# Last attention: rotated and latent channels of two heads in two slots, and scores as 64-row products in two row groups

**Profiler page.** The page is one execution under the profiler, slowest core; times in us unless marked ns, Lnnn a source line. Parts: engine busy times, 40 slices in busy tenths (PEclk is TensorE's granted clock), DMA queues, the critical chain, the costliest instruction groups (busy, mean ns, idle before and its releaser), DMA issues.

```text
span 786.4 us, 14578 instructions
## 1 busy us (share of the span) xinstructions
PE 676.0 (86%) x5052; PEld 560.2 (71%) x5052; DVE 601.8 (77%) x1657; ACT 480.0 (61%) x1203; POOL 413.6 (53%) x535
## 2 busy tenths in 40 slices
PE   4999979867899899799989898886868998989884
PEld 3887867644699556588877687765658888988752
DVE  6775379898757797987789989885658787777647
ACT  4553567749554597577766666654136888877710
POOL 3444757955400254245634775776711666655644
PEclk9999978989899999999999999999878999989988
DMA  8985013100200400291000110144442888787392
GB/s 326 305 279 201 2 56 98 65 1 1 44 1 1 192 10 1 84 366 50 1 1 10 53 61 23 62 153 140 132 158 87 269 270 277 250 259 247 107 376 99
DMA packets 47522, 100.63 MB, mean 128 GB/s; under 512 B 7349, under 2 KB 27782, under 8 KB 45940
## 3 DMA queue, kind: packets, MB, share of 16 engines
q1 hardware_dynamic: 40196, 82.46, 31.3%
q0 software_dynamic: 7248, 17.18, 6.0%
HBM read 60.17 MB, written 43.12 MB: 131 GB/s over the span
## 4 chain that ended last, share of the span: by engine, by line
PE 35%; DVE 33%; ACT 15%; POOL 6%; issue 6%; another core or an unknown queue 3%; DMA 1%; SPq 0%; DVEq 0%; POOLq 0%; ACTq 0%
PE bank L320 8%; PE bank L322 7%; PE bank L321 7%; DVE sc L2086 3%; DVE qf L2050 3%; PE bank L2676 3%; DVE qf L2045 2%; ACT p L2020 2%; DVE X L2491 1%; ACT w7h L2176 1%; ACT p L985 1%; ACT ye L2764 1%; PE bank L1966 1%; DVE st L346 1%
## 5 line engine op out<-in xcount | busy, mean ns | idle before, releaser
L2887 POOL DMA_INDIRECT rows_out<-ye,di x87 | 92.6, 1064 | 65.1 <-ACT ye L2764 44.0
L2124 POOL TENSOR_SCALAR p<-p,ri 128x256 f32<-128x256 f32 x128 | 73.9, 588 | 71.9 <-DVE ri L2080 71.2
L2020 ACT ACTIVATE p<-sc,mn 128x256 f32<-128x256 f32 x128 | 64.1, 502 | 37.7 <-DVE mn L2086 35.7
L2354 POOL DMA_INDIRECT slots_in<-row,si x64 | 65.9, 1030 | 20.6 <-issue 15.3
L320 PE MATMUL bank<-x7h,w7h 128*96 128x192 f32 x232 | 64.3, 277 | 10.0 <-DVE h L2831 6.7
L320 PE MATMUL bank<-w7h,h7h 96*128 96x256 f32 x164 | 51.4, 313 | 18.7 <-DVE h7l L2467 15.3
L321 PE MATMUL bank<-x7l,w7h 128*96 128x192 f32 x232 | 60.4, 261 | 0.0
L322 PE MATMUL bank<-x7h,w7l 128*96 128x192 f32 x232 | 60.2, 260 | 0.0
L360 POOL TENSOR_TENSOR rs<-ve,neghalf 128x2 f32<-128x2 f32 x32 | 23.2, 726 | 60.9 <-DVE ve L354 60.6
L1953 PE MATMUL bank<-ident,p 128*128 128x128 f32 x256 | 41.1, 284 | 14.2 <-POOL p L2124 13.7
L2181 DVE TENSOR_TENSOR w7l<-w7f,w7h 128x640 fp32r<-128x640 f32 x60 | 49.2, 820 | 3.9 <-issue 1.7
(11 more groups left out here) (448 smaller groups left out, 2582.5 us busy)
## 6 DMA issues: line engine op xcount, KB each, us to landing
w7f<-in_w SPq DMA_DIRECT2D x64, 320.0 KB
xe<-slots_in SPq DMA_DIRECT2D x29, 432.0 KB
slots_in<-zt SPq DMA_DIRECT2D x7, 1728.0 KB, 18.9
rows_out<-zt SPq DMA_DIRECT2D x8, 1024.0 KB, 10.6
rw<-rows_out SPq DMA_DIRECT2D x4, 2048.0 KB
w0raw<-in_w SPq DMA_DIRECT2D x3, 768.0 KB
wo<-in_w_o SPq DMA_DIRECT2D x1, 2048.0 KB
raw<-in_w SPq DMA_DIRECT2D x2, 704.0 KB
```

The costliest lines, as they stand in the source:

```text
L2020: a = A.activation(m.p6[k2 % 5][:, s, :], m.sc6[k2 % 3][:, s, :], ACT.Exp, bias=m.mn6[k2 % 5][:, s:s + 1], scale=-1.0, accum_out=m.su6[k2 ...
L2124: i = G.tensor_scalar(m.p6[j][:, s, :], m.p6[j][:, s, :], m.ri6[j][:, s:s + 1], 1.0, ALU.mult, ALU.mult)
L2354: G.indirect_dma_start(out=m.buf_in, out_offset=bass.IndirectOffsetOnAxis(ap=m.si7[:, t, j:j + 1], axis=0), in_=m.row7[:, t, :], in_offset ...
L2887: G.indirect_dma_start(out=m.buf_out, out_offset=bass.IndirectOffsetOnAxis(ap=m.di7[:, q:q + 1], axis=0), in_=m.ye7[q % NY][:], in_offset= ...
```

**Old kernel.**

| | us |
|---|---|
| median of 3 runs | 748.31 (747.05 to 748.66) |
| span of the profiled execution | 786.4 |
| PE busy in it | 676.0 |
| DVE busy | 601.8 |
| ACT busy | 480.0 |
| POOL busy | 413.6 |
| first to last `qs` of the last attention (32 pairs) | 322.94 to 510.6 |

**Computes.**

```
kv_c = kv @ W_kvc                      # 64 latent channels per key
q_c = q @ W_dq                         # 96 channels per query
q_nope = q_c @ W_uq; q_rope = _rope(q_c @ W_qr)
k_nope = kv_c @ W_uk; k_rope = _rope(kv_c @ W_kr)
scores = (q_nope . k_nope + q_rope . k_rope) / sqrt(192)
scores = where(key in window of the query, scores, NEG)
out = softmax(scores) @ (kv_c @ W_uv) @ W_o
```

**Change tried.**

- In `QW6`, slot 0 of a pair has the rotated columns of both heads (128), slot 1 the latent columns of both.
- `tensor_query`: bank 0 takes the rotated channels of both heads in its first half and the swapped ones in its second; bank 1 takes the latent channels of both. Nine matmuls as before. The last three wait in addition for `Ql` of the pair before.
- DVE multiplies `qs` and `qf` in 256 columns each and adds once, 128 rows. The latent channels go past this: ACT casts them from bank 1 to slot 1 of `Qh` and DVE takes their low part from bank 1. So ACT has two casts of 256 columns for one of 512, and DVE two low parts of 256 for one of 512.
- `tensor_score` runs at odd k alone, both halves at once: 24 matmuls of 64 rows, in turn on rows 0 to 63 into bank 2 (head 0) and on rows 64 to 127 into bank 3 (head 1). It waits until both halves of the pair before are masked.
- DVE: the first half's mask stands behind `Ql` at odd k, the second half's at the head of even k, ahead of `op6l`.
- The router's PE steps use bank 0. `cosa` is half as large and comes in two transfers. In `l3p` one copy and one subtraction of 1024 columns stand for two of 512 each.

```diff
@@ l3p
-        r, c = slice(4 * half, 4 * half + 4), slice(64 - 64 * s, 128 - 64 * s)
-        return src, by2h[:, r, s, c], by2l[:, r, s, c]
+        r, c = slice(4 * half, 4 * half + 4), slice(64 * s, 64 * s + 64)
+        return src, by2h[:, r, 1, c], by2l[:, r, 1, c]
...
-        for s in range(2):
-            A.copy(by2h[:, :, s, 64 * s:64 * s + 64], qr2[:, :, s, :]).then_inc(qrh.sem, 1)
+        A.copy(by2h[:, :, 0, :], qr2).then_inc(qrh.sem, 1)
@@ l3x, tensor_query
-        for s in range(2):
-            hd = 2 * p + s
-            out = B[0][:, s * 256:s * 256 + 256]
-            T.matmul(out, m.QWh[:, hd, :], m.qch[:, w], start=True, stop=False)
-            T.matmul(out, m.QWh[:, hd, :], m.qcl[:, w], start=False, stop=False)
-            T.matmul(out, m.QWl[:, hd, :], m.qch[:, w], start=False, stop=True)
         c = slice(p * 128, p * 128 + 128)
-        mm3(T, B[1][:, 0:256], m.QSh[:, c], m.QSl[:, c], m.qch[:, w], m.qcl[:, w], True, True).then_inc(qp.sem, 1)
...
+        mm3(T, B[0][:, 0:256], m.QWh[:, 2 * p, :], m.QWl[:, 2 * p, :], m.qch[:, w], m.qcl[:, w], True, True)
+        mm3(T, B[0][:, 256:512], m.QSh[:, c], m.QSl[:, c], m.qch[:, w], m.qcl[:, w], True, True).then_inc(qp.sem, 1)
+        if k:
+            T.wait_ge(*qll.at(k))
+        mm3(T, B[1][:, 0:256], m.QWh[:, 2 * p + 1, :], m.QWl[:, 2 * p + 1, :], m.qch[:, w], m.qcl[:, w], True,
+            True).then_inc(qlat.sem, 1)
+
+    def tensor_score(k):
...
+        T.wait_ge(*qll.at(k + 1))
+        T.wait_ge(*qrl.at(k + 1))
...
+            T.wait_ge(*mn.at(2 * k))
+        low, high = slice(0, 64), slice(64, 128)
+        rope = ((low, m.KAh, m.KAl), (high, m.KBh, m.KBl))
+        latent = ((low, m.KBh, m.KBl), (high, m.KAh, m.KAl))
+        Qh, Ql = m.Qh[k % 2], m.Ql[k % 2]
+        for q in range(2):
+            c = slice(q * 128, q * 128 + 128)
+            for j, heads in enumerate((rope, latent)):
+                for n in range(3):
+                    for s, (r, Kh, Kl) in enumerate(heads):
+                        i = T.matmul(B[2 + s][:, q * 256:q * 256 + 256], (Qh, Qh, Ql)[n][r, j, c], (Kh, Kl, Kh)[n][r, w],
+                                     start=(j == 0 and n == 0), stop=(j == 1 and n == 2))
         i.then_inc(sc.sem, 1)
@@ l3x, lists of the engines
-            if 3 <= k < 67:
-                tensor_score(k - 3)
+            if 3 <= k < 67 and k % 2:
+                tensor_score((k - 3) // 2)
...
     def scalar_query(q):
+        A.wait_ge(*qlat.at(q + 1))
+        A.copy(m.Qh[q % 2][:, 1, :], B[1][:, 0:256]).then_inc(qlh.sem, 1)
         A.wait_ge(*qa.at(q + 1))
-        A.copy(m.Qh[q % 2][:], m.qf[q % 2][:]).then_inc(qh.sem, 1)
+        A.copy(m.Qh[q % 2][:, 0, :], m.qf[q % 2][:]).then_inc(qrh.sem, 1)
...
-        V.tensor_tensor(m.qs[j][:], B[1][:, 0:256], m.sint[:], ALU.mult).then_inc(qs.sem, 1)
-        V.tensor_tensor(m.qf[j][:], B[0][:].rearrange("p (s n) -> p s n", s=2), m.cosa[:],
-                        ALU.mult).then_inc(qf.sem, 1)
+        V.tensor_tensor(m.qs[j][:], B[0][:, 256:512], m.sint[:], ALU.mult).then_inc(qs.sem, 1)
+        V.tensor_tensor(m.qf[j][:], B[0][:, 0:256], m.cosa[:], ALU.mult).then_inc(qf.sem, 1)
         V.wait_ge(*qf.at(q + 1))
-        for s in range(2):
-            half = slice(64 * s, 64 * s + 64)
-            v = V.tensor_tensor(m.qf[j][half, s, :], m.qf[j][half, s, :], m.qs[j][half, :], ALU.add)
-        v.then_inc(qa.sem, 1)
+        V.tensor_tensor(m.qf[j][:], m.qf[j][:], m.qs[j][:], ALU.add).then_inc(qa.sem, 1)
...
+            if 3 <= k < 67 and k % 2 == 0:
+                vector_masked(k - 3)
```

More of the change, by code:

```diff
@@ L836, in sync @@
             S.dma_start(dst[:], io[name]).then_inc(m.w6ld.sem, 16)
-        for dst, name in ((m.cosa, "cosa"), (m.sint, "sint"), (m.cosk, "cosk")):
+        for s in range(2):
+            half = slice(64 * s, 64 * s + 64)
+            S.dma_start(m.cosa[half, :], io["cosa"][half, s, :]).then_inc(m.tabld.sem, 16)
+        for dst, name in ((m.sint, "sint"), (m.cosk, "cosk")):
             S.dma_start(dst[:], io[name]).then_inc(m.tabld.sem, 16)
```

83 lines of the change are left out of this document (37 added, 46 removed).

**Effect.** Faster: a run takes 0.85% less time than it did.

The changed kernel takes 742.09 us (median of 20 runs, 741.26 to 750.3), the kernel before in the same session 749.22 (20 runs): ratio 0.9915, 95% interval 0.9895 to 0.9936. By the ratio that is 6.4 us faster (the two medians lie 7.1 apart), where 12.8 were forecast. The time lies in the range. The mechanism, rows overlapping, was right. Half of the expected gain is missing, and part of the gain that is there goes with the clock and not with the work.

A forecast was written before the change was run, and what follows sets the result against it. No single engine bounds the stage: PE nearly full and a DVE-ACT ring in quiet pairs, DVE and PE nearly level with the router. Stretch gains sum to -13.5 us profiled, over 1.051 is 12.8: 735.5 us, range 727 to 743.

The forecast's parts named there:

- No overlap: Rival, PE's scores: 64-row matmuls run one by one, +1.42 us per pair, 771 us in all; chance 0.06.
- the first is +0.03, the second is there already, I take 0: PE's tile shape change: first score pair +0.03 us; the 0.21 from scores to `out` is there today, so 0.
- drained twice: Rival, PE: waits at both shape changes until the last matmul is through, +0.2 us per pair, 741.5 us; chance 0.10.
- one slow first slot (0.20) falls away: PE's scores: one block instead of two saves a slow first slot, -0.08 us per pair.
- the quiet stretch: Nine pairs without router work: PE at 5.31 us each plus 0.4 for waits, 48.2 us, a gain of 3.0.
- the ring's pace: Loop of dependences between DVE and ACT in each quiet pair: 4.6 to 4.7 us, below PE's 5.31.
- it still fits: DVE's second mask before PE's next scores: 2.2 us to spare, under 2 us of router work ahead of it.
- each would cost its lateness on PE: New waits of PE on DVE: cost nothing while PE leads, their lateness if DVE fell 2 us behind.
- I take the quiet stretch's idle, 1.6: First router stretch: 46.2 us of PE work plus 1.6 idle gives 47.8, -3.4; second likewise 48.6, -3.9.
- DVE's saving: DVE's work per pair: `qf` -0.26, one addition for two -0.43, `Ql` in two +0.08, sum -0.61 us.
- the tail: Behind the last query: one cut pair and the shorter path of its scores, -0.4 us.
- swallowed: Rival, behind the stage: the stalls or the scatters' chain take back 6 us or more, 742 us; chance 0.10.

The follow-up runs named there:

- e5: The kernel before, unaltered, in a second profiled execution: 757.69 us, one run.
- e3: Changed kernel with scores as 12 products of 128 rows instead of 24 of 64, so other sums: 744.92 us, ratio 0.989 to the kernel before.
- e7: Changed kernel with the query ahead of the turn in even k on PE: 745.99 us, ratio 0.9935 to the kernel before.
- e2: Changed kernel with the second half's mask ahead of the router's steps on DVE: 743.05 us, ratio 0.9875 to the kernel before.
- e6: Changed kernel with DVE's one addition of 128 rows put back to two of 64: 753.42 us, ratio 1.0021 to the kernel before.
- e9: Changed kernel with DVE's latent low part in 8 of 256 columns from the third query on, scores not the reference's: 742.53 us, ratio 0.99.
- e10: Changed kernel with the second half's mask ahead of DVE's router steps and the rotated low part on POOL: 736.37 us, ratio 0.9795 to the kernel before.

**Why the prediction was half right.**

By its own terms, in us of the profile (forecast, measured against before and e5, whose half clocks are in the measured column):

| term | forecast | measured |
|---|---|---|
| first four pairs | -1.7 | -2.5 |
| quiet nine | -3.0 | -2.9 |
| router 1 | -3.4 | -0.25 |
| router 2 | -3.9 | -1.0 |
| last two | -1.1 | -0.7 |
| behind the last query | -0.4 | +3.0 |
| sum | -13.5 | -4.4 |

**Right: overlap.** Rows 0 to 63 and 64 to 127 do run at once, and the 32-row form of the earlier trace rows was a good model of 64 rows. "No overlap" is dead.

**Wrong in size: the change of shape.** The step "the first is +0.03, the second is there already, I take 0" priced the scores' first slot and the way out, and left out the way in, from the turn's last matmul to the first score. It is +0.17 (e3). That is the size of the rival "drained twice" (+0.2), at one of its two places. The Trainium skill, page "TensorEngine Tiling (Array Packing)", section "Key Properties", says that a change of tiling mode drains the engine. This case's trace agrees in kind for full height to 64 rows, at 0.17 us. From 64 rows to `out`'s 64 columns it shows 0.20, the same as from full height. The trace of before had the way in, too, ahead of the 32-row products of the earlier trace rows and against full height:

```profile
126.36 0.27 PE L922 MATMUL bank<-ident,p 128*128 128x128 f32 x1
126.56 0.39 PE L909 MATMUL bank<-CNh,hnsh 32*128 32x256 f32 x2
...
366.69 0.27 PE L1953 MATMUL bank<-ident,p 128*128 128x128 f32 x1
366.72 0.36 PE L320 MATMUL bank<-KAh,Qh 128*128 128x256 f32 x1
```

The first product of the new shape starts 0.20 behind the last turn, and never less ahead of any of the fourteen blocks of such products, where one of full height starts 0.03 behind it. I looked only at what came behind the block's first row. In after it is again 0.20 (358.83 to 359.03), and PEld's row begins only there (359.03), after 0.17 us without a load; at full height the load begins ahead of its product (366.69).

**Wrong: "one slow first slot (0.20) falls away" (-0.08).** There was nothing to save. Turns start 0.11 apart, the first product behind them only 0.03 later, and its slot is then 0.20 long. Both steps together are 0.23, which is one turn and one ordinary slot of 0.12. In after the query stands behind that turn and has the same 0.20. e7, which moves it, gets nothing for it. So the account is 5.31 + 0.17 + 0.08, and -0.05 because a turn that started behind a wait took 0.41 in the earlier trace rows and takes 0.36 now: 5.51.

**Right by offsetting errors: the quiet stretch.** With 5.51 on PE nine pairs should take 49.6, and I measured 48.3 by `qs`. The first three of them ran at the ring's pace of 4.82 to 4.91 (forecast 4.6 to 4.7): PE had finished the query 1.7 us before DVE took it at the start of the stretch, and three pairs used this lead up; later PE held. The stretch's number alone would have made a wrong step look right.

**Wrong: "it still fits".** The step on new waits gave the second mask 2.2 us to spare and put under 2 us of router work ahead of it. The work was counted, the waiting wasn't: DVE stands 1.98 at the logits and 1.09 at the counts, with the mask queued behind. That costs 1.0 per router stretch and 2.3 of the 3.0 in "behind" (e2). The rule I wrote down myself (each would cost its lateness on PE) was right.

**Wrong: "I take the quiet stretch's idle, 1.6".** This is the largest term. PE is idle 3.9 and 4.2 us in the router stretches, so 2.3 and 2.6 of the 6.0 missing there; the rest is PE's own work, 47.07 and 47.21 us busy for the 46.2 and 47.0 taken. The forecast compared sums (DVE 42.4 of 47.8, so room) and not pairs: DVE is full in four of eight. The sums were of a stretch at a clock of 0.97, too, so that the base of the second had about 1.2 us in it that isn't work, and that of the first up to 1.5.

**Wrong in size: DVE's saving.** Forecast -0.61 per pair, measured by the earlier trace rows and the table of after -0.39 quiet (40.14 to 36.67 over nine) and -0.38 with the router (47.30 to 44.24 over eight). Lines of DVE in 386.5 to 437.5 of after (busy, mean ns, idle before):

```profile
L2065 DVE TENSOR_TENSOR Ql<-qf,Qh 128x256 fp32r<-128x256 f32 x8 | 4.8, 596 | 0.3
L2058 DVE TENSOR_TENSOR qf<-qf,qs 128x256 f32<-128x256 f32 x8 | 4.8, 595 | 0.3
L2056 DVE TENSOR_TENSOR qf<-bank,cosa 128x256 f32<-128x256 f32 x8 | 3.3, 416 | 0.0
```

I had priced these three and L2063 (401 ns) at 0.42. The two that read a bank take that; the two that read only SBUF take 0.60 in the mean, seven of the additions 0.61 to 0.63 and the low part 0.41 to 1.26. The last section shows when. e6 and e9 show what 0.4 us of DVE is worth in these stretches: 2.5 (and 3.5 with half the clock in it), and 1.1 to 1.4.

**Wrong: the tail.** I took the shorter path of the last pair's scores for a gain of 0.4. It is +3.0. DVE behind the last `qs` (501.26) of after, the logits and the counts:

```profile
506.44 0.29 DVE L2293 COPY lo<-bank 128x128 f32<-128x128 f32 x1 [1.98 <-PE bank L2286]
...
507.95 0.42 DVE L2073 CUSTOM_DVE_ANT_0 sc<-bank,nm 128x256 f32<-128x256 f32 x1
...
513.36 0.29 DVE L2330 TENSOR_TENSOR sl<-bank,mk 128x128 f32<-128x128 f32 x1 [1.98 <-PE bank L2316]
```

And of before, in e5, behind its last `qs` at 519.16:

```profile
523.07 0.29 DVE L2281 COPY lo<-bank 128x128 f32<-128x128 f32 x1 [0.16 <-PE bank L2274]
...
528.14 0.29 DVE L2318 TENSOR_TENSOR sl<-bank,mk 128x128 f32<-128x128 f32 x1 [0.40 <-PE bank L2304]
```

The counts are used 8.98 us behind the last `qs` before (9.50 in the first execution) and 12.10 after: +3.1, and everything behind them follows (the additions to `X` come 21.26 and 24.36 behind). Of this, 1.3 is there at the logits already (3.91 and 5.18 behind the last `qs`), and it stays in e2. On PE of after:

```profile
506.24 1.05 PE L1962 MATMUL bank<-ident,p 128*128 128x128 f32 x8
508.87 0.35 PE L1951 MATMUL bank<-KAh,Qh 64*128 64x256 f32 x1 [1.58 <-DVE mn L2073]
...
512.42 0.48 PE L2311 MATMUL bank<-base,ones 1*128 1x128 f32 x2
```

PE waits 1.58 for the second mask, which waits behind the logits; then the last block of scores, now of both halves, stands ahead of `out`, y and the router's counts (L2311). That block starts 7.6 behind the last `qs`. Before, the last half's block started 5.2 behind it (524.38 in e5), without a wait, and the half ahead of it at 523.23. With the mask first (e2) the counts are used 10.44 behind, and "behind" is 61.24, 0.7 above before.

Of the 9.1 us missing, 6.0 are the router stretches and 3.4 the tail (the first, the quiet and the last pairs together gave 0.3 more than forecast). e10 mends both: -12.4 in the stage and +0.7 behind, and its router stretches lose 3.1 and 3.3, nearly what was forecast for the change (about 1.2 of the 3.3 are before's half clock, and some of the 3.1). It needed two things that the change lacks. What remains unexplained is 1 us between the stage's table and the ratio (4.4 or 5.4 against 6.4), which lies inside the interval.

**Luck.** The time, 742.09, lies at the rivals "drained twice" (741.5) and "swallowed" (742), and neither is what happened. "Drained twice" had PE as the bound of all stretches, which it isn't in those with the router, and the 3.0 us lost behind the stage were no stalls. Part of what brings the time into the range is the clock's: by the estimate above the gain without it would be 3.4 to 4.9 us, and 748.31 less that lies outside.

**What to carry to other kernels.**

A merged block on one engine waits for the last of its inputs, so look at what is queued ahead of that input on its own engine, its waits too and not only its work, above all in the last turn of the loop, where nothing hides it. Price a change of tile shape from the instruction ahead of it, not from the first in the new shape. Where two engines are nearly level, see what each is worth alone (here 0.4 us of DVE per pair was about 8 us, and 0.2 of PE was 2) and look at single turns of the loop and not at their sum, before the busier one is cut. Before rows of two kernels are compared, look whether their clock is the same: here up to 3 of 7.4 us were not the work's.
